# Cross-attentions: logit factor and value bias folded into earlier and later work, and one row maximum over two banks

**Trace summary.** The page is one execution under the profiler, slowest core; times in us unless marked ns, Lnnn a source line. Parts: engine busy times, 40 slices in busy tenths (PEclk is TensorE's granted clock), DMA queues, the critical chain, the costliest instruction groups (busy, mean ns, idle before and its releaser), DMA issues.

```text
span 1325.4 us, 21952 instructions
## 1 busy us (share of the span) xinstructions
PE 1176.5 (89%) x6672; PEld 939.5 (71%) x6672; DVE 1015.6 (77%) x2370; ACT 662.2 (50%) x1708; POOL 575.9 (43%) x544
## 2 busy tenths in 40 slices
PE   6947498899989934788999999999899999999899
PEld 3423156699974412356899999998699999999868
DVE  6479946698863499757788888888788888888862
ACT  4330033488853300044666666666566666666662
POOL 2455500366734465101554555555155555554600
PEclk9978698999999968799999999999999999999999
DMA  5640010200012920021100110111011101010000
GB/s 204 79 48 0 0 32 0 104 1 1 1 34 57 108 71 0 5 52 52 45 25 28 32 31 28 36 36 33 5 37 37 31 21 35 28 59 20 5 1 33
DMA packets 34874, 48.22 MB, mean 36 GB/s; under 512 B 3586, under 2 KB 27652, under 8 KB 34180
## 3 DMA queue, kind: packets, MB, share of 16 engines
q1 hardware_dynamic: 34820, 47.54, 15.4%
HBM read 36.00 MB, written 1.05 MB: 28 GB/s over the span
## 4 chain that ended last, share of the span: by engine, by line
DVE 29%; ACT 13%; issue 11%; PE 9%; DVEq 1%; ACTq 1%; SPq 0%; DMA 0%; POOL 0%
DVE NM L1593 7%; ACT PT3h L1164 5%; ACT P L1174 4%; DVE NS L1596 3%; DVE PT3l L1601 3%; DVE V L1579 3%; DVE C3l L1619 3%; DVE AR L1360 2%; PE bank L522 2%; PE bank L773 2%; PE bank L775 1%; PE bank L774 1%; DVE X L1586 1%; DVE HB L1299 1%; PE bank L635 1%
## 5 line engine op out<-in xcount | busy, mean ns | idle before, releaser
L1830 POOL TENSOR_TENSOR P<-P,RI 128x257 f32<-128x257 f32 x256 | 151.9, 616 | 273.1 <-DVE RI L1607 273.1
L1174 ACT ACTIVATE P<-bank,NS 128x257 f32<-128x257 f32 x256 | 119.5, 473 | 199.7 <-DVE NS L1596 187.6
L635 PE MATMUL bank<-AR,CONST 128*128 128x512 f32 x144 | 85.2, 754 | 75.5 <-DVE AR L1388 75.5
L1360 DVE TENSOR_TENSOR_SCAN AR<-AR,S 128x256 f32<-128x256 f32 x128 | 149.1, 1234 | 1.7 <-DVE AR L1388 0.5
L1601 DVE TENSOR_TENSOR PT3l<-bank,PT3h 128x512 fp32r<-128x512 f32 x128 | 88.6, 692 | 76.7 <-ACT PT3h L1164 74.6
L635 PEld LDWEIGHTS bank<-AR,CONST 128*128 128x128 f32 x144 | 34.3, 247 | 125.0 <-DVE AR L1388 83.4
L1773 POOL TENSOR_TENSOR AR<-AR 128x2048 f32<-128x2048 f32 x14 | 83.7, 5979 | 69.7 <-DVE AR L1360 58.9
L1792 POOL TENSOR_TENSOR P1R<-P1R,RI 128x512 f32<-128x512 f32 x64 | 85.7, 1339 | 52.1 <-DVE RI L1494 52.1
L511 PE MATMUL bank<-AR,WRK 128*128 128x512 f32 x208 | 98.3, 629 | 2.8 <-ACT AR L1006 2.8
L1593 DVE TENSOR_REDUCE NM<-bank 128x1 f32<-128x257 f32 x256 | 95.4, 413 | 0.2
L1823 POOL TENSOR_TENSOR V3l<-V,V3h 128x512 fp32r<-128x512 f32 x64 | 82.9, 1296 | 20.6 <-ACT V3h L1160 20.6
(11 more groups left out here) (211 smaller groups left out, 3806.2 us busy)
## 6 DMA issues: line engine op xcount, KB each, us to landing
AR<-AR SPq DMA_DIRECT2D x80, 128.0 KB, 6.1
WQK<-in_w SPq DMA_DIRECT2D x32, 256.0 KB, 2.6
KV<-in_w SPq DMA_DIRECT2D x2, 2048.0 KB, 8.3
WV<-in_wv SPq DMA_DIRECT2D x16, 256.0 KB, 2.6
WO<-in_w SPq DMA_DIRECT2D x32, 128.0 KB, 2.0
WRK<-in_wrk SPq DMA_DIRECT2D x1, 3200.0 KB, 11.9
WRK<-in_wrk SPq DMA_DIRECT2D x1, 2304.0 KB, 12.6
BV<-in_bv SPq DMA_DIRECT2D x16, 128.0 KB, 2.9
```

What stands on the lines that cost most here:

```text
L635: last = nc.tensor.matmul(banks[q][:, :], IDENT, src[:, 2 * q:2 * q + 2, :], start=(n == 0), stop=(n == 8), skip_group_check=True)
L1174: nc.scalar.activation(P3[:, s % 2, tt, 0:T + 1], banks[tt][:, 0:T + 1], ACT.Exp, scale=D3 ** -0.5, bias=NS3[:, s % 2, tt:tt + 1], accum_o ...
L1360: nc.vector.tensor_tensor_scan(SS[k % 2][:, d, 1:T + 1], WS[:, k, :], AK[k % 2][:, d, :], S0[:, S * k + d:S * k + d + 1], ALU.mult, ALU.ad ...
L1830: nc.gpsimd.tensor_tensor(P3[:, s % 2, tt, 0:T + 1], P3[:, s % 2, tt, 0:T + 1], RI3[:, s % 2, tt:tt + 1].to_broadcast([P, T + 1]), ALU.mul ...
```

**Old kernel.**

| what | before |
|---|---|
| time, median of 3 executions | 1323.88 us (1322.31 to 1324.48) |
| span of the profiled execution | 1325.4 us |
| mean granted TensorE clock | 0.955 |
| TensorE matmuls busy (PE) | 1176.5 us, 89% of the span |
| VectorE busy (DVE) | 1015.6 us, 77% |
| ScalarE busy (ACT) | 662.2 us, 50% |
| GpSimd busy (POOL) | 575.9 us, 43% |
| DMA packets, bytes | 34874, 48.22 MB |

**Computes.**

```python
def _cross_attention(q_in, kv_in, wq, bq, wk, bk, wv, bv, wo, bo, bias_k, bias_v):
    ...
    qh = (q_in @ wq + bq).reshape(b, q_len, H, K)
    kh = (kv_in @ wk + bk).reshape(b, t, H, K)
    vh = (kv_in @ wv + bv).reshape(b, t, H, K)
    kh = jnp.concatenate([kh, jnp.broadcast_to(bias_k, (b, 1, H, K))], axis=1)
    vh = jnp.concatenate([vh, jnp.broadcast_to(bias_v, (b, 1, H, K))], axis=1)
    scale = jnp.sqrt(jnp.asarray(K, q_in.dtype))
    logits = jnp.einsum('bqhk,bthk->bhqt', qh, kh) / scale
    weights = jax.nn.softmax(logits, axis=-1)
    ctx = jnp.einsum('bhqt,bthk->bqhk', weights, vh).reshape(b, q_len, H * K)
    return ctx @ wo + bo
...
h = _layer_norm(x, ln1_scale, ln1_offset)
x = res + _cross_attention(h, xf_1, wq1, bq1, ...)
...
h = _layer_norm(x, ln2_scale, ln2_offset)
x = res + _cross_attention(h, xf_2, wq2, bq2, ...)
h = _layer_norm(x, ln_mlp_scale, ln_mlp_offset)
h = jax.nn.gelu(h @ w_fc1 + b_fc1, approximate=False) @ w_fc2 + b_fc2
return x + h
```

**Patch.**

- The factor `D3 ** -0.5` of the logits is multiplied once into the scale and offset of the two layer norms ahead of the attentions and into the query biases (`scale_queries`). The exponential no longer has a scale.
- One `tensor_reduce` over banks 0 and 1, which are now one tensor of two banks, gives both row maxima with their sign turned. The instruction `NS3` is gone, and so is the wait of each half for itself.
- The weights of a row sum to 1, so the value bias can be added after the attention: `bias_v - bv` goes with the weight of the extra key, and `bv` with a row of ones, both in the product with the bias rows at the end of each attention (`part_biases`, and row `H3` of `BVD`). The values are split straight from the bank: ScalarE writes the high part, VectorE the low part. The `BV` loads, the copy `V3` and GpSimd's `values_low` are gone.
- The biases are read from `VECA` at a head's own column; a copy of two columns, for ScalarE alone, is made by ScalarE.
- Two loads of the value biases by columns come at the start.

```diff
+        BVOWN = AUX[:, 0:(H3 - 1) * 33 + 1:33]
...
-        banks = [stack.enter_context(nc.psum_tensor(f"bank{i}", [P, 512], F32)) for i in range(8)]
+        BOTH = stack.enter_context(nc.psum_tensor("bank01", [P, 2, 512], F32))
+        banks = [BOTH[:, 0, :], BOTH[:, 1, :]] + [stack.enter_context(nc.psum_tensor(f"bank{i}", [P, 512], F32))
+                                                 for i in range(2, 8)]
...
-                    eng.wait_ge(v_added, 4 * I + n + 1)
+                    eng.wait_ge(v_lo, 4 * I + n + 1)
...
+            for a in range(2):
+                with nc.allow_non_contiguous_dma("value biases by columns"):
+                    sp.dma_start(BVC[:, a, :], bv_in[H3 // 2 * a:H3 // 2 * (a + 1), :].rearrange("i (k p) -> p (i k)", p=P)
+                                 ).then_inc(ld_bv, 16)
...
-                sp.dma_start(WAUX[a][H3:H3 + 1, :], rows_in[a:a + 1, :]).then_inc(ld_bo, 16)
+                sp.dma_start(WAUX[a][H3 + 1:H3 + 2, :], rows_in[a:a + 1, :]).then_inc(ld_bo, 16)
...
-                pe.wait_ge(ld_aux, 16 * (a + 1))
+                pe.wait_ge(bias_parted, 2 * a + 2)
...
+            def head_biases(H, par):
+
+                nc.scalar.copy(HB[:, par, :], VECA[:, BQ:BQ + 64].rearrange("p (w h) -> p w h", w=2)
+                               [:, :, bass.ds(H, 1)].squeeze(2)).then_inc(hb_ready, 1)
+
...
-                act.wait_ge(hb_ready, H + 1)
                 nc.scalar.copy(K3h[:, par, :, T:KEYS],
-                               HB[:, par, 2:3].unsqueeze(2).to_broadcast([P, B, 2])).then_inc(key_hi, 1)
+                               VECA[:, bass.ds(BIASK + H, 1)].unsqueeze(2).to_broadcast([P, B, 2])).then_inc(key_hi, 1)
 
...
-                    act.wait_ge(v_added, 4 * I + n + 1)
-                    nc.scalar.copy(V3h[:, m:m + 2, :], V3[:, n % 2, :, :]).then_inc(v_hi, 1)
+                    act.wait_ge(v_full, 4 * I + n + 1)
+                    nc.scalar.copy(V3h[:, m:m + 2, :],
+                                   banks[bank][:, :].rearrange("p (m d) -> p m d", m=2)).then_inc(v_hi, 1)
...
             def weights3(I, s):
...
-                act.wait_ge(s3_shift, G + 1)
...
+                act.wait_ge(s3_max, G + 1)
                 for tt in range(2):
                     nc.scalar.activation(P3[:, s % 2, tt, 0:T + 1], banks[tt][:, 0:T + 1], ACT.Exp,
-                                         scale=D3 ** -0.5, bias=NS3[:, s % 2, tt:tt + 1],
+                                         bias=NM3[:, s % 2, tt:tt + 1],
                                          accum_out=RS3[:, s % 2, tt:tt + 1]).then_inc(p3_ready, 1)
...
                     if s == 0 and not final:
+                        act.wait_ge(qk_hi, 8 * I + 4)
                         qk_high(2 * I + 2, 0)
+                        head_biases(2 * I + 2, 0)
                     if s == 4 and not final:
+                        act.wait_ge(qk_hi, 8 * I + 8)
                         qk_high(2 * I + 3, 1)
+                        head_biases(2 * I + 3, 1)
...
-            def head_biases(H, par):
-
-                nc.vector.tensor_scalar(HB[:, par, :], VECA[:, BQ:HMASK].rearrange("p (w h) -> p w h", w=3)
-                                        [:, :, bass.ds(H, 1)], 1.0, None, ALU.mult).then_inc(hb_ready, 1)
+            def scale_queries():
+
+                for v in (slice(LN3, LN3 + 8), slice(BQ, BQ + 32)):
+                    nc.vector.tensor_scalar(VECA[:, v], VECA[:, v], D3 ** -0.5, None, ALU.mult).then_inc(q_scaled, 1)
...
-                    head_biases(0, 0)
-                    head_biases(1, 1)
+                    scale_queries()
...
+                                                       VECA[:, bass.ds(BQ + H, 1)],
...
                 elif kind == "v":
-                    dve.wait_ge(v_full, 4 * I + n + 1)
-                    dve.wait_ge(ld_bv, 16 * (I + n // 4 + 1))
-                    if not (isinstance(I, int) and 4 * I + n < 2):
-                        dve.wait_ge(v_lo, 4 * I + n - 1)
-                    nc.vector.tensor_tensor(V3[:, n % 2, :, :],
+                    m = 2 * (n % 4)
+                    dve.wait_ge(v_hi, 4 * I + n + 1)
+                    nc.vector.tensor_tensor(V3l[:, m:m + 2, :],
                                             banks[bank][:, :].rearrange("p (m d) -> p m d", m=2),
-                                            BV[:, :].unsqueeze(1).to_broadcast([P, 2, 2 * D3]),
-                                            ALU.add).then_inc(v_added, 1)
+                                            V3h[:, m:m + 2, :].bitcast(F32), ALU.subtract).then_inc(v_lo, 1)
                 else:
                     v = slice(2 * (n % 4), 2 * (n % 4) + 2)
...
             def row_max(I, s):
-                G = 8 * I + s
-                for tt in range(2):
-                    dve.wait_ge(s3_ready, 2 * G + tt + 1)
-                    nc.vector.tensor_reduce(NM3[:, s % 2, tt:tt + 1], banks[tt][:, 0:T + 1], AX_X,
-                                            ALU.max).then_inc(s3_max, 1)
-                dve.wait_ge(s3_max, 2 * G + 2)
-                nc.vector.tensor_scalar(NS3[:, s % 2, :], NM3[:, s % 2, :], -D3 ** -0.5, None,
-                                        ALU.mult).then_inc(s3_shift, 1)
+                dve.wait_ge(s3_ready, 2 * (8 * I + s) + 2)
+                nc.vector.tensor_reduce(NM3[:, s % 2, :], BOTH[:, :, 0:T + 1], AX_X, ALU.max,
+                                        negate=True).then_inc(s3_max, 1)
...
-                        if s == 0 and not final:
-                            dve.wait_ge(qk_lo, 8 * I + 4)
-                            dve.wait_ge(key_hi, 2 * I + 1)
-                            dve.wait_ge(key_lo, 2 * I + 1)
-                            head_biases(2 * I + 2, 0)
                         if s == 1:
-                            dve.wait_ge(hb_ready, 2 * I + 2)
                             key_bias_low(2 * I + 1, 1)
-                        if s == 4 and not final:
-                            dve.wait_ge(qk_lo, 8 * I + 8)
-                            dve.wait_ge(key_lo, 2 * I + 2)
-                            head_biases(2 * I + 3, 1)
                         if s == 5 and not final:
-                            dve.wait_ge(hb_ready, 2 * I + 3)
                             key_bias_low(2 * I + 2, 0)
...
-                nc.vector.memset(PB[:, :, 16:17], 1.0).then_inc(pb_one, 1)
+                nc.vector.memset(PB[:, :, H3:H3 + 2], 1.0).then_inc(pb_one, 1)
...
+            def part_biases(a):
+
+                pool.wait_ge(ld_bv, 32)
+                pool.wait_ge(ld_aux, 16 * (a + 1))
+                nc.gpsimd.tensor_tensor(BVOWN, BVOWN, BVC[:, a, :], ALU.subtract).then_inc(bias_parted, 1)
+                nc.gpsimd.tensor_scalar(BVD[:, :, H3], BVC[:, a, :], 1.0, None, ALU.mult).then_inc(bias_parted, 1)
...
+                if li == 1:
+                    part_biases(0)
...
+                if li == 1:
+                    part_biases(1)
...
-            def values_low(I, n):
-                m = 2 * (n % 4)
-                pool.wait_ge(v_hi, 4 * I + n + 1)
-                nc.gpsimd.tensor_tensor(V3l[:, m:m + 2, :], V3[:, n % 2, :, :],
-                                        V3h[:, m:m + 2, :].bitcast(F32), ALU.subtract).then_inc(v_lo, 1)
```

More of the change, by code:

```diff
@@ L68, in build_program @@
         S0 = sb("S0", [P, S * S])
+        BVC = sb("BVC", [P, 2, H3])
         CTh = sb("CTh", [P, C, NTOK], F32R)
@@ L122, in build_program @@
             WO3 = sb("WO3", [P, E], F32, scope)
-            BV = sb("BV", [P, 2 * D3], F32, scope)
-            HB = sb("HB", [P, 2, 3], F32, scope)
+            HB = sb("HB", [P, 2, 2], F32, scope)
             WOh = sb("WOh", [P, 2, E], F32R, scope)
             WOl = sb("WOl", [P, 2, E], F32R, scope)
-            V3 = sb("V3", [P, 2, 2, 2 * D3], F32, scope)
             V3l = sb("V3l", [P, TILES, 2 * D3], F32R, scope)
@@ L133, in build_program @@
             NM3 = sb("NM3", [P, 2, 2], F32, scope)
-            NS3 = sb("NS3", [P, 2, 2], F32, scope)
             RS3 = sb("RS3", [P, 2, 2], F32, scope)
@@ L233, in build_program @@
         hb_ready = sem("hb_ready")
+        q_scaled, bias_parted = sem("q_scaled"), sem("bias_parted")
         h_rows, h_hi, h_lo, wqk_hi, wqk_lo, wo_hi, wo_lo, wv_hi, wv_lo, key_hi, key_lo = (
@@ L236, in build_program @@
                              "key_hi", "key_lo"))
-        qk_full, qk_hi, qk_lo, v_full, v_added, v_hi, v_lo, o_full, o_added = (
-            sem(n) for n in ("qk_full", "qk_hi", "qk_lo", "v_full", "v_added", "v_hi", "v_lo", "o_full",
+        qk_full, qk_hi, qk_lo, v_full, v_hi, v_lo, o_full, o_added = (
+            sem(n) for n in ("qk_full", "qk_hi", "qk_lo", "v_full", "v_hi", "v_lo", "o_full",
                              "o_added"))
-        s3_ready, s3_max, s3_shift, p3_ready, p3_inv, p3_scaled, p3_bias, p3_turned, pt3_hi, pt3_lo = (
-            sem(n) for n in ("s3_ready", "s3_max", "s3_shift", "p3_ready", "p3_inv", "p3_scaled", "p3_bias",
```

(23 more changed lines are left out.)

**Effect.** The edit saved 1.6% of the run time.

The kernel after takes 1303.29 us (median of 4 executions, 1302.43 to 1304.57), the kernel before on the same chip 1324.18 us. The ratio is 0.9841, with a 95% interval of 0.9828 to 0.9855: 20.9 us faster.

A forecast was written before the change was run, and what follows sets the result against it. TensorE was taken to bound the kernel, losing about 1.2 us a pair to waits through VectorE. 16 pairs at 0.7 us give 11 us, the ends about 1 us: 1323.9 - 12 = 1312 us, between 1303 and 1323.

The forecast's parts named there:

- TensorE, busy for 79.86 of 80 us, still lost time in each pair: In the attention pairs, small waits hide in TensorE's busy time: about 1.2 us lost a pair, at most 19 us.
- the loss lies in the units without values: Units without product "v": four took 16.64 us, 1.0 us over 15.6, with the chain of waits through VectorE.
- the estimate of 3.9 us: TensorE's own time for a unit without "v": 8204 columns at the rate of 11276 in 5.37 us.
- the 15.6 us of TensorE: Four units without "v", 912.03 to 928.67 us: took 16.64 us, 1.0 us over this.
- 0.7 us a pair for all 16 pairs: Gain in the attention pairs: most of the 1.0 us lost in units without "v", 11 us in all.
- the 1 us "at the ends": At the ends, a further gain of about 1 us beside the 11 us of the pairs.
- the value bias is neutral: On VectorE, the value bias stays one instruction, a subtraction in place of an addition; no gain or loss counted.
- GpSimd's subtraction for the values is off the path: In the value path, GpSimd loses its subtraction for the values, counted as off the path; no gain given.
- The way to a slower kernel: VectorE waits for ScalarE's value copy (0.62 us); 0.3 us in 64 units with "v", about 1343 us; slower: 0.11.

The follow-up runs named there:

- the first four experiments: To kernel before: factor and maximum changed, 1307.46 us; factor alone, two maxima, 1309.63. To kernel after: factor's instruction put back, 1318.28; value path put back, 1309.19.

**Why the prediction was nearly right, and where it was not.**

It forecast 1312 us, between 1303 and 1323; the kernel takes 1303.29 us, 0.3 us inside the lower edge, and took 1307.1 us when it was timed again.

**Main cause.** In the kernel before, VectorE's work and its waits for ScalarE made a round of 38.5 us for each pair in the first loop, and TensorE, whose own instructions take 37.4 us, followed it. The factor's instruction, which VectorE ran between the row maximum and the exponential, stood in that round in each unit, and taking it out brings the whole gain. With that instruction and the second maximum removed alone, the kernel took 1307.5 us against 1326.1 us before, and the attentions, from TensorE's first transposes of the weights in them to its last, took 606.0 us, as with the whole change (605.9; before 625.4). With an instruction in its place put back into the finished kernel, 10.4 us of these 19.5 us were lost in its trace (616.3 us), 7.8 us of them in the four pairs outside the loops, and the time rose to 1318.3 us. In the loops the other part of the change alone would have done as well, as told below.

**That TensorE, busy for 79.86 of 80 us, still lost time in each pair** was right. Forecast was a loss of about 1.2 us a pair, at most 19 us in all; a loop pair fell from 38.2 to 38.7 us to 37.4 us, with either part of the change alone and with both, and the attentions gave 19.5 us. The Trainium skill says in "Perfetto Trace Analysis", section "Identifying the Most-Contended Engine", that the busy share of matmuls is no good measure and the share of the weight loads a better one. Here the weight loads went from 212.57 of 230.84 us (92.1%) to 210.59 of 224.30 us (93.9%) in six loop pairs; the start-to-start times of the units showed the loss more sharply.

**That the loss lies in the units without values** was right: three of the four in a loop pair took 4.0 to 4.45 us, and all four take 3.95 to 4.00 us, close to the estimate of 3.9 us. The rows from which I read its size were not of the loops, though. The 16.64 us from 912.03 to 928.67 us lie in pair 7, which begins at 906.02 and is outside them. They hold 102 matmuls, where the same four units of a loop pair hold 120 in 16.92 us, and TensorE is busy for only 14.10 us of them. So the 15.6 us of TensorE that I set against them are not theirs, and the difference of 1.0 us came out near the loops' own by chance.

**The size was off in two terms.** I took 0.7 us a pair for all 16 pairs, 11 us. The 12 loop pairs gave 1.0 us each, 12.0 us. The four pairs that stand outside the loops gave 8 us, 1.4 and 1.3 us in pairs 0 and 8, 2.1 and 3.2 us in pairs 7 and 15. In the last two the units without values have fewer products (22 or 24 matmuls in place of 28 to 34), so TensorE is not the limit there, and in pair 7 the chain of waits runs through VectorE's maxima and the factor. In pair 7, three units in a row went from 4.29, 3.78 and 4.11 us to 4.27, 3.20 and 3.22 us. I had not looked at these pairs apart; the 1 us "at the ends" did not come.

**That the value bias is neutral** was wrong. I counted it as one VectorE instruction before and after, and left out who waits for it. With the value bias alone moved behind the attention and the values split straight from the bank, the kernel took 1317.4 us against 1326.5 us, and its loop pairs fell to 37.4 us with the factor still there. The step that failed is that I looked for the loss only where it showed. The limit of a loop pair was one round of VectorE's work and its waits for ScalarE; it showed in the units without values because TensorE is short there. The addition of the bias stood in that round: ScalarE waited for it, and the turned weights stood behind ScalarE's copy. Either part takes more than the 1.1 us a pair that TensorE left to gain: without the factor and the second maximum VectorE had 1.7 us less work a pair (186.4 us in six pairs in place of 196.8), and with the value bias moved it waited 1.6 us less. So the parts do not add up: in the loops 11.5 us and 11.8 us alone, 12.0 us together. Only the factor's part also frees the four outer pairs, which the move of the value bias leaves at 136.8 us of 137.5.

**That GpSimd's subtraction for the values is off the path** was not run by itself. The trace of the kernel before fits it: in six loop pairs 30 small VectorE instructions were held up by a GpSimd instruction, and all of them ended with one of its subtractions for the weight matrices, none with that for the values.

**The way to a slower kernel**, in which VectorE waits for ScalarE's copy of the values, exists (16.3 us in six loop pairs) but took the place of the longer wait for the turned weights (28.6 us, now 3.6), and GpSimd's scaling still ends 2.1 us ahead of its turn, in the unit that I read.

**What is chance.** The two traces differ by 4.9 us ahead of the attentions, where the change hardly acts. In a second trace of the same finished kernel 3 us of that were gone (the first transposes of weights at 636.6 us in place of 633.6). These stretches, 205 to 235 us, are of the kernel before, of the kernel after, and of the kernel after again (the last three columns are granted clock, DMA share and GB/s):

```profile
205.00:235.00 30.00, 26.24 (x101) 18.88 (x100) 19.89 (x44) 9.32 (x16) 2.04 (x2) 0.89 0.00 1
```

```profile
205.00:235.00 30.00, 26.24 (x107) 19.76 (x106) 19.71 (x39) 9.60 (x16) 2.04 (x2) 0.94 0.00 1
```

```profile
205.00:235.00 30.00, 26.23 (x101) 18.97 (x100) 18.52 (x37) 9.63 (x16) 2.04 (x2) 0.89 0.00 1
```

After an idle stretch of 3.76 us TensorE ran for a while at 1.2 GHz, and for how long differs between executions of one program: over the same 30 us the granted clock was 0.94 in one execution of the kernel after and 0.89 in the other. What remains of the 4.9 us, about 2 us, is within the spread of the kernel before, whose eight executions beside the first four experiments ranged over 7.8 us.

**What to carry to other kernels.**

When an engine is busy all the time and still loses, look for the engines that never wait for it, whatever the busy shares say, and count their work and their waits for each other as one round. Look at all engines of the round: with the factor alone removed, or the value bias alone moved, VectorE still did not wait for TensorE though TensorE's 37.4 us a pair had become the limit, and only ScalarE's waits for TensorE (6.3 and 5.0 us in six pairs, none before) told it. When a change has two parts that each shorten such a round past the next limit, try each alone; their gains do not add, and here the one that also shortened the serial stretches at the ends was worth more. Look at the smallest instructions between two engines: a factor for two numbers a row took 0.17 to 1.19 us in a unit, and ScalarE's exponential stood behind it.

**What the runs showed of the hardware.**

- A maximum over two banks in one instruction (128 x 514) takes 0.69 us; two instructions of 128 x 257 take 0.75 us together. Joining them saved VectorE little.
- A small VectorE instruction within SBUF can last until a GpSimd instruction beside it ends: 1.01 us against 0.17 us for 2 numbers a row. Of the 128 factor instructions in the attentions of the kernel before, 39 took more than 0.3 us, and each of them ended within 0.03 us of the end of a GpSimd instruction. When that instruction was gone, the next one of its kind took 0.82 us in the same place.
- Reading the bias at a head's own column, with an address from a register, cost nothing that can be seen: the subtraction for queries takes 745 ns on average in the loop pairs, and took 746 ns with the copied bias.
- The two loads of the value biases by columns, 2048 single numbers each, kept the engine that issues them busy for 13.5 us at the start, against 0.4 to 0.9 us for each other load there. It cost nothing here: the next transfer was issued at 43.97 us, in the kernel before at 44.54 us.
